# One residual subtraction per chunk moved from VectorE to GpSimd in the low-frequency projections, with one semaphore for each channel tile

## The chip, the cores and the metric

The kernel is one program on the 8 cores of one Trainium2 chip. Each core has five engines with an instruction queue of their own: TensorE (PE, with its weight loads shown as PEld), VectorE (DVE), ScalarE (ACT), GpSimd (POOL) and SyncE (SP, which only starts transfers here). They meet through semaphores. The metric is the device time of the slowest core in microseconds; 1652.12 us is the median of three runs before the change (1650.8 to 1656.86).

## The reference

The input `x` is (2, 384, 96, 96). Layer 0 normalises it by groups, projects it and attends in two ways: high heads inside 2x2 windows, low heads with keys and values from 2x2 means of the normalised input. Layer 1 is a displaced depthwise 5x5 convolution. Cut to what matters here:

```
xn = group_norm(x)                                   # 32 groups, per batch element
lofi:  q = xn @ Wl_q                                 # all 9216 tokens, 6 heads of 32
       xp = mean of xn over 2x2 windows              # 2304 tokens
       k, v = split(xp @ Wl_kv)
       out = softmax(q k^T / sqrt(32)) v @ Wl_proj + bl_proj
hifi:  the same inside each 2x2 window, with Wh_qkv, Wh_proj
x = x + concat(hifi, lofi)
x = x + displaced_depthwise_conv(group_norm(x), offset)
```

## The kernel before

Four cores work on one batch element. Two of them have the role HIGH (odd cores: window attention) and two the role LOW (even cores: low attention). All cores run one program, and each engine branches on its role. The stages are: group statistics (to about 70 us), then on a LOW core `low_projections` (about 71 to 203 us, the function that is changed), then attention with output projection, then the convolution. A LOW core ends last; an odd core ends near 580 us.

`low_projections` works in 6 chunks of 1536 tokens (loop variable `s`), and within a chunk in 3 channel tiles (`ct`, `CT` = 3) of 128 channels. To multiply in 16 bits without losing precision, each value is split into a high part and the rest:

- `xn` (named `lxn` in the trace): the normalised chunk in f32, one buffer per channel tile. VectorE makes it for chunk 0, ScalarE (`normalise`, L811) for the others.
- `xh` (`lxh`): its f16 copy, by ScalarE (`high_part`, L819), two buffers.
- `xl` (`lxl`): `xn - xh` in f16, by VectorE (`low_part`, L881), two buffers. This is the operation that the change moves for one tile of three.
- `pool4` (`pool`): the sum of the four tokens of a window, three additions of 128x384 per channel tile, so nine per chunk. VectorE makes them for chunk 0 (`first_sums`, L874), GpSimd for chunks 1 to 5 (`window_sums`, L857). It has one buffer.
- `ph`, `pl`: the same split of `pool4`, `ph` by ScalarE (L826), `pl` by VectorE (L886).

TensorE works through 9 units per chunk: five of `q` (`q main` 0 to 2, `q side` 0 and 1), then `k main`, `k side` and two of `v`. Each unit fills one PSUM bank of a ring of four. ScalarE moves the high half of a unit out (`move`, L797), and VectorE then the rest (`rest`, L894). Between them stand row maxima for the attention (`max_unit0` on TensorE, L765; `read_unit0` on VectorE, L899), with two buffers.

The order on each engine is written out by hand. `HIGH_BEHIND` and `LOW_BEHIND` say behind which unit `n` of chunk `s` the parts of chunk `s + 1` stand. GpSimd runs only the additions, chunk by chunk and tile by tile. The waits that matter:

- `window_sums(s, ct)` waits for `xn` of that tile and, since `pool4` has one buffer, for `pl` of chunk `s - 1` (`pool.wait_ge(pl_done, s)`).
- ScalarE's `pooled_high(s)` waits for all nine additions; on ScalarE it stands ahead of `high_part(s + 1, 0)` and of the `move` of unit 1.
- VectorE's `pooled_low(s)` waits for `ph` and stands behind the `rest` of unit 1.
- TensorE's first unit of a chunk waits for `xh` and `xl` of each channel tile just ahead of that tile's matmuls.
- ScalarE's `normalise(s, ct)` overwrites `xn`, so it waits for `xh`, `xl` and the additions of chunk `s - 1` in that tile.

In the HIGH role's `window_attention` GpSimd already does this subtraction for all three tiles (L469, tile `hxl`), in the same shape and types.

Of the kernel before, what the change touches and what calls it, by code (L numbers as in the profile page):

```python
# [547 lines left out]
def low_projections(nc, roles, x, x_ring, wh, wl, mean_rstd, q_dram, k_dram, v_dram, q_ring, k_ring, v_ring, max_split, step_value):  # L548
# [27 lines left out]
    LOW_BEHIND = {1: 0, 4: 1, 7: 2}  # L576
# [28 lines left out]
    with ExitStack() as ctx:  # L605
# [19 lines left out]
        x_loaded, xn_done, xh_done, xl_done = [sem(f"lx_loaded{i}") for i in range(2)], sem("lxn_done"), sem("lxh_done"), sem("lxl_done")  # L625
# [7 lines left out]
        def halves(s, kind, i):  # L633

            if kind == "q main":
                at = slice(i * BANK, (i + 1) * BANK)
                return q_main[:, 0, at], q_main[:, 1, at], BANK, 1 / W_UP
            if kind == "q side":
                at = slice(i * BANK, min((i + 1) * BANK, QSIDE))
                return q_side[:, 0, at], q_side[:, 1, at], at.stop - at.start, 1 / W_UP  # L640
            k_st = k_main if kind == "k main" else k_side
            return k_st[:, s % 2, 0, :], k_st[:, s % 2, 1, :], k_st.shape[3], MEAN

# [70 lines left out]
        def _(pe):  # L714
            def unit(s, n):
# [21 lines left out]
                else:  # L737
# [9 lines left out]
                    for m, (ct, a, b) in enumerate(terms):  # L747
                        if n == 0 and m % 3 == 0:

                            pe.wait_ge(xh_done, CT * s + ct + 1)  # L750
                            pe.wait_ge(xl_done, CT * s + ct + 1)
# [25 lines left out]
        def _(act):  # L777
# [22 lines left out]
            def normalise(s, ct):  # L800
# [3 lines left out]
                act.wait_ge(xl_done, CT * (s - 1) + ct + 1)  # L804
# [39 lines left out]
        def _(pool):  # L844
# [14 lines left out]
            with pool.If(roles["gpsimd"] == LOW):  # L859
                nc.gpsimd.memset(k_ring[3 * D:3 * D + 2, :, :], step_value).then_inc(rows_set, 1)  # L860
                pool.wait_ge(rows_set, 1)
                for s in range(1, CHUNKS):
                    for ct in range(CT):
                        window_sums(s, ct)

        @block.vector
        def _(dve):
# [7 lines left out]

            def low_part(s, ct):

                dve.wait_ge(xh_done, CT * s + ct + 1)
                if s >= 2:
                    dve.wait_ge(unit_done, unit_no(s - 2, Q_UNITS[-1]) + 1)  # L880
                nc.vector.tensor_tensor(xl[:, s % 2, ct, :], xn[:, ct, :], xh[:, s % 2, ct, :], ALU.subtract).then_inc(xl_done, 1)  # L881
# [33 lines left out]
            with dve.If(roles["vector"] == LOW):  # L915
# [4 lines left out]
                for ct in range(CT):  # L920
                    low_part(0, ct)
                for ct in range(CT):
                    first_sums(ct)
                for s in range(CHUNKS):
                    for n in range(UNITS):
# [4 lines left out]
                        if n in LOW_BEHIND and s + 1 < CHUNKS:  # L930
                            low_part(s + 1, LOW_BEHIND[n])
# [909 lines left out]
```

## Time and profile before

| | |
|---|---|
| median of 3 runs | 1652.12 us (1650.8 to 1656.86) |
| the profiled execution, device time | 1649.38 us |
| its span, slowest core (core 2) | 1647.6 us |
| spans of the other LOW cores (0, 4, 6) | 1646.3, 1647.2, 1645.3 us |
| spans of the HIGH cores (1, 3, 5, 7) | 578.9 to 581.8 us |
| busy over the whole span: PE, DVE, ACT, POOL | 1492.7, 1399.8, 1197.5, 1351.8 us |

The profile is one execution, shown on its slowest core. The device time holds the span and 1.8 us around it, and lies 2.7 us under the median of the runs. A timeline row reads: start and length in us, engine, line, operation, output<-input, shapes, count; in brackets the idle time ahead of it and what ended it. Rows of several instructions are merged.

### The profile page before, as it was taken

Reading aid. Unit: us, or ns where it says so; the run is one execution under the profiler, and the core shown is the slowest. Engines: PE = TensorE matmul, PEld = TensorE weight load, DVE = VectorE, ACT = ScalarE, POOL = GpSimd, SP = SyncE. Lnnn points to the kernel's source line nnn. Section 1 sums busy time; section 2 is a strip of 40 time slices with the busy share of each in tenths; the row PEclk is TensorE's granted clock in tenths of the full one; section 3 lists DMA queues with packets and bytes.
Section 4 is the critical chain, followed back from the end, with each engine's and each line's share of the span. In section 5 each row is a group of like instructions: output and inputs, shape, how many; then the busy total and the mean of one; then the engine's idle time right before and its main releaser. Section 6 shows DMA issues by size and latency. Waiting matters only on the chain. (4 is left out here: it accounts for less than half of the span.)

```text
span 1647.6 us, 53260 instructions; the slowest of 8 cores (578.9 to 1647.6 us)
## 1 busy us (share of the span) xinstructions
PE 1492.7 (91%) x23474; PEld 763.1 (46%) x23474; DVE 1399.8 (85%) x1503; ACT 1197.5 (73%) x2188; POOL 1351.8 (82%) x661
## 2 busy tenths in 40 slices
PE   0078788999999999999999999999999999999868
PEld 0044433465444444444455584445444445443328
DVE  7678787999999899999999998999998999897354
ACT  2278466788888887888888887888888878788602
POOL 2257327899999999999999999999999999999700
PEclk9989989999999999999999999999999999999989
DMA  9757498889989899999998999999998989989886
GB/s 290 240 184 228 104 197 169 167 175 191 190 180 201 182 186 189 189 201 188 191 186 183 200 185 187 191 191 191 199 188 182 188 184 192 189 177 184 187 217 146
DMA packets 115129, 312.49 MB, mean 190 GB/s; under 512 B 53994, under 2 KB 66890, under 8 KB 113770
## 3 DMA queue, kind: packets, MB, share of 16 engines
q0 software_dynamic: 40896, 223.36, 68.3%
q1 hardware_dynamic: 72426, 82.99, 17.9%
q8 instruction: 186, 3.05, 0.7%
q10 hardware_dynamic: 1568, 2.66, 0.5%
q14 instruction: 53, 0.43, 0.1%
HBM read 57.81 MB, written 25.88 MB: 51 GB/s over the span
## 5 line engine op out<-in xcount | busy, mean ns | idle before, releaser
L1491 DVE TENSOR_REDUCE part_max<-max_ps 128x1 f32<-128x1024 f32 x945 | 1117.6, 1216 | 111.8 <-PE max_ps L1244 104.6
L1354 ACT ACTIVATE probs<-score_ps 128x512 f32<-128x512 f32 x1944 | 1044.9, 598 | 215.6 <-PE score_ps L1259 214.2
L1427 POOL TENSOR_TENSOR prob_sum<-prob_sum,probs 128x1536 f32<-128x1536 f32 x247 | 954.7, 3865 | 13.4 <-DMA probs<-probs 7.7
L1259 PE MATMUL score_ps<-q_ring,k_ring 98*32 98x512 f16 x7776 | 664.2, 381 | 18.9 <-DMA q_ring<-maxima 17.8
L1244 PE MATMUL max_ps<-k_ring,q_ring 96*32 96x512 f16 (+1 forms) x8400 | 588.8, 360 | 10.4 <-DVE part_max L1491 5.0
L1270 PE MATMUL out_ps<-probs,v_ring 128*32 128x384 f32 x5184 | 541.0, 487 | 0.1
L1259 PEld LDWEIGHTS score_ps<-q_ring,k_ring 98*32 98x32 f16 x7776 | 229.2, 96 | 322.8 <-issue 119.8
L1408 POOL DMA_DIRECT2D probs<-probs x284 | 314.7, 1151 | 53.2 <-PE out_ps L1270 48.6
L1244 PEld LDWEIGHTS max_ps<-k_ring,q_ring 96*32 96x32 f16 x8400 | 245.4, 97 | 229.5 <-issue 65.6
L1270 PEld LDWEIGHTS out_ps<-probs,v_ring 128*32 128x32 f32 x5184 | 172.6, 110 | 108.1 <-issue 2.1
L1427 POOL TENSOR_TENSOR prob_sum<-probs 128x1536 f32<-128x1536 f32 x36 | 126.9, 3526 | 21.1 <-issue 21.0
L1435 POOL TENSOR_TENSOR o_norm<-out_sb,recip 128x384 f32<-128x384 f32 x36 | 54.4, 1511 | 12.2 <-DMA attention_out<-o_norm 11.5
L1369 ACT ACTIVATE sum_sb<-score_ps 128x384 f32<-128x384 f32 x35 | 17.2, 491 | 54.5 <-PE score_ps L1279 54.5
L260 PE MATMUL g_ps<-mean_sq,to_g 128*32 128x2 f32 x6 | 0.5, 191 | 61.2 <-DVE mean_sq L215 61.2
L857 POOL TENSOR_TENSOR pool<-lxn 128x384 f32<-128x384 f32 x15 | 21.8, 1455 | 40.3 <-DVE pl L886 35.1
L753 PE MATMUL lring_ps<-lxh,wh 128*128 128x512 f16 (+2 forms) x126 | 33.0, 356 | 18.7 <-ACT lxh L819 15.4
L857 POOL TENSOR_TENSOR pool<-pool,lxn 128x384 f32<-128x384 f32 x30 | 43.9, 1464 | 2.4
L204 DVE BATCH_NORM_STATS2 gn_stats<-pieces 128x6 f32<-128x512 f32 x54 | 32.8, 679 | 11.0 <-DMA pieces<-x 11.0
L881 DVE TENSOR_TENSOR lxl<-lxn,lxh 128x1536 f16<-128x1536 f32 x18 | 36.2, 2020 | 1.6 <-ACT lxh L819 1.6
L1279 PE MATMUL score_ps<-prob_sum,ones 128*32 128x384 f32 x280 | 30.0, 500 | 8.0 <-POOL prob_sum L1427 8.0
L1465 DVE STREAM_TRANSPOSE sum_t<-sum_sb 128x384 f32<-128x384 f32 x36 | 20.5, 569 | 19.2 <-ACT sum_sb L1369 10.5
L1476 DVE STREAM_TRANSPOSE recip<-recip_t 128x384 f32<-128x384 f32 x36 | 20.4, 568 | 18.0 <-ACT recip_t L1380 18.0
(146 smaller groups left out, 761.8 us busy)
## 6 DMA issues: line engine op xcount, KB each, us to landing
probs<-probs POOLq DMA_DIRECT2D x284, 768.0 KB, 7.8
x_ring<-x SPq DMA_DIRECT2D x18, 768.0 KB, 6.7
pieces<-x SPq DMA_DIRECT2D x8, 1536.0 KB, 23.7
q_ring<-q_parts SPq DMA_DIRECT2D x96, 96.0 KB, 6.2
attention_out<-o_norm SPq DMA_DIRECT2D x36, 192.0 KB
probs<-attention_out SPq DMA_DIRECT2D x5, 1152.0 KB, 15.0
q_parts<-q_main SPq DMA_DIRECT2D x12, 384.0 KB, 4.2
xb<-x_mine SPq DMA_DIRECT2D x24, 144.0 KB, 4.6
```

What stands on the lines that cost most here:

```text
L204: nc.vector.bn_stats(stats[:, ct, at:at + 6], pieces[:, n % BUFS, i * STAT:(i + 1) * STAT])\
L753: last = nc.tensor.matmul(ring_ps[row:row + rows, bank, 0:width], (wh, wl)[a][:, ct, col + first:col + first + rows], src[b][:, ct, at:at ...
L857: nc.gpsimd.tensor_tensor(pool4[:, ct, :], first, view[:, i], ALU.add).then_inc(summed, 1)
L881: nc.vector.tensor_tensor(xl[:, s % 2, ct, :], xn[:, ct, :], xh[:, s % 2, ct, :], ALU.subtract).then_inc(xl_done, 1)
L1244: last = nc.tensor.matmul(max_ps[strip * D:(strip + 1) * D, b, to:to + n], q_ring[0:3 * D, t % SLOTS, col:col + D], k_ring[0:3 * D, t // C ...
L1259: last = nc.tensor.matmul(score_ps[strip * D:(strip + 1) * D, n % SCORE_BANKS, :], k_ring[0:3 * D + 2, t // CHUNKS % 2, col:col + D], q_ri ...
L1270: last = nc.tensor.matmul(out_ps[quarter * D:(quarter + 1) * D, 0:QUARTER], v_ring[:, t // CHUNKS % 2, kb * D:(kb + 1) * D], slot(t, kb)[: ...
L1354: nc.scalar.activation(probs[:, kb % RING, at:at + BANK], score_ps[:, n % SCORE_BANKS, :], ACT.Exp, scale=SCALE).then_inc(drained, 1)
L1408: pool.dma_start(slot(t, 2 * pair), slot(t, 2 * pair + 1), accum_op=ALU.add).then_inc(paired[turn % 3], 16)
L1427: nc.gpsimd.tensor_tensor(whole, first, slot(t, 2 * pair), ALU.add).then_inc(adds_done, 1)
L1435: nc.gpsimd.tensor_tensor(o_norm[:, :], out_sb[:, t % 2, :], recip[:, :], ALU.mult).then_inc(o_ready, 1)
L1491: nc.vector.tensor_reduce(out, src, AX.X, ALU.max).then_inc(last_read if ends_tile(g) else max_read, 1)
```

## The change

`LOW_BEHIND` loses its middle entry, so VectorE no longer makes `xl` of channel tile 1. A new constant `POOL_LOW = 1` names that tile. `low_part` moves out of VectorE's block and takes the engine as an argument. GpSimd calls it once ahead of its loop for chunk 0 and then behind the additions of tile 1 in each chunk. The one counter `xl_done` becomes three, one per tile, since two engines now count; the waits of TensorE and ScalarE name the tile's own.

```diff
-    LOW_BEHIND = {1: 0, 4: 1, 7: 2}
+    LOW_BEHIND = {1: 0, 7: 2}
+    POOL_LOW = 1
...
-        ... xl_done = ..., sem("lxl_done")
+        ... xl_done = ..., [sem(f"lxl_done{ct}") for ct in range(CT)]
...
+        def low_part(engine, tensor_tensor, s, ct):
+
+            engine.wait_ge(xh_done, CT * s + ct + 1)
+            if s >= 2:
+                engine.wait_ge(unit_done, unit_no(s - 2, Q_UNITS[-1]) + 1)
+            tensor_tensor(xl[:, s % 2, ct, :], xn[:, ct, :], xh[:, s % 2, ct, :], ALU.subtract).then_inc(xl_done[ct], 1)
...
-                            pe.wait_ge(xl_done, CT * s + ct + 1)
+                            pe.wait_ge(xl_done[ct], s + 1)
...
-                act.wait_ge(xl_done, CT * (s - 1) + ct + 1)
+                act.wait_ge(xl_done[ct], s)
...
                 pool.wait_ge(rows_set, 1)
+                low_part(pool, nc.gpsimd.tensor_tensor, 0, POOL_LOW)
                 for s in range(1, CHUNKS):
                     for ct in range(CT):
                         window_sums(s, ct)
+                        if ct == POOL_LOW:
+                            low_part(pool, nc.gpsimd.tensor_tensor, s, ct)
...
                 for ct in range(CT):
-                    low_part(0, ct)
+                    if ct != POOL_LOW:
+                        low_part(dve, nc.vector.tensor_tensor, 0, ct)
...
                         if n in LOW_BEHIND and s + 1 < CHUNKS:
-                            low_part(s + 1, LOW_BEHIND[n])
+                            low_part(dve, nc.vector.tensor_tensor, s + 1, LOW_BEHIND[n])
```

GpSimd's queue from the start of `low_projections`, before (`pool` are the window sums, `lxl` the low part):

```order
L860 MEMSET k_ring 2x4608
L857 TENSOR_TENSOR pool<-lxn 128x384 [waits pl_done,lxn_done,rows_set]
L857 TENSOR_TENSOR pool<-pool,lxn 128x384 [waits pool_summed] x2
L857 TENSOR_TENSOR pool<-lxn 128x384 [waits pl_done,lxn_done]
L857 TENSOR_TENSOR pool<-pool,lxn 128x384 [waits pool_summed] x2
```

The same place now:

```order
L868 MEMSET k_ring 2x4608
L650 TENSOR_TENSOR lxl<-lxn,lxh 128x1536 [waits lxh_done,rows_set]
L865 TENSOR_TENSOR pool<-lxn 128x384 [waits pl_done,lxn_done]
L865 TENSOR_TENSOR pool<-pool,lxn 128x384 [waits pool_summed] x2
L865 TENSOR_TENSOR pool<-lxn 128x384 [waits pl_done,lxn_done]
L865 TENSOR_TENSOR pool<-pool,lxn 128x384 [waits pool_summed] x2
L650 TENSOR_TENSOR lxl<-lxn,lxh 128x1536 [waits lxh_done]
L865 TENSOR_TENSOR pool<-lxn 128x384 [waits pl_done,lxn_done]
```

One subtraction stands ahead of all additions and one between the additions of tile 1 and tile 2 of every chunk.

VectorE's queue in chunk 1, from `low_part` of tile 1 to the last row maxima, before (`part` are the row maxima, `k_main` and `k_side` the rests of those units):

```order
L894 SCALAR_TENSOR_TENSOR q_side<-lring_ps,q_side 128x256 [waits lact_evac]
L881 TENSOR_TENSOR lxl<-lxn,lxh 128x1536 [waits lunit_done,lxh_done]
L899 TENSOR_REDUCE part<-max_ps 128x2 [waits max0_filled]
L894 SCALAR_TENSOR_TENSOR k_main<-lring_ps,k_main 128x384 [waits lact_evac]
L899 TENSOR_REDUCE part<-max_ps 128x2 [waits max0_filled]
L894 SCALAR_TENSOR_TENSOR k_side<-lring_ps,k_side 128x192 [waits lact_evac]
L881 TENSOR_TENSOR lxl<-lxn,lxh 128x1536 [waits lunit_done,lxh_done]
```

And now:

```order
L898 SCALAR_TENSOR_TENSOR q_side<-lring_ps,q_side 128x256 [waits lact_evac]
L903 TENSOR_REDUCE part<-max_ps 128x2 [waits max0_filled]
L898 SCALAR_TENSOR_TENSOR k_main<-lring_ps,k_main 128x384 [waits lact_evac]
L903 TENSOR_REDUCE part<-max_ps 128x2 [waits max0_filled]
L898 SCALAR_TENSOR_TENSOR k_side<-lring_ps,k_side 128x192 [waits lact_evac]
L650 TENSOR_TENSOR lxl<-lxn,lxh 128x1536 [waits lunit_done,lxh_done]
```

The subtraction of tile 1 is gone from VectorE's queue; that of tile 2 keeps its place.

## Rows read from the trace of the kernel before

**Rows 1.** Spans: core, us from first to last instruction, TensorE clock.

```profile
core 2: 1647.6 us, clock 0.982
```

**Rows 2.** Windows, core 2: PE, PEld, DVE, ACT, POOL busy (x), PEclk, DMA.

```profile
160.00:180.00 20.00, 17.59 (x138) 9.56 (x136) 17.41 (x20) 15.40 (x20) 14.27 (x11) 1.00 0.51 152
```

**Rows 3.** Timeline, GpSimd, core 2, chunks 1 to 5.

```profile
94.10 2.35 POOL L857 TENSOR_TENSOR pool<-lxn 128x384 f32<-128x384 f32 x1 [18.87 <-DVE pl L886]
...
112.80 2.38 POOL L857 TENSOR_TENSOR pool<-lxn 128x384 f32<-128x384 f32 x1 [5.19 <-DVE pl L886]
...
132.19 2.39 POOL L857 TENSOR_TENSOR pool<-lxn 128x384 f32<-128x384 f32 x1 [5.84 <-DVE pl L886]
...
150.92 2.38 POOL L857 TENSOR_TENSOR pool<-lxn 128x384 f32<-128x384 f32 x1 [5.19 <-DVE pl L886]
153.38 2.09 POOL L857 TENSOR_TENSOR pool<-pool,lxn 128x384 f32<-128x384 f32 x2
...
156.49 3.47 POOL L857 TENSOR_TENSOR pool<-pool,lxn 128x384 f32<-128x384 f32 x2
...
160.99 3.47 POOL L857 TENSOR_TENSOR pool<-pool,lxn 128x384 f32<-128x384 f32 x2
169.64 2.38 POOL L857 TENSOR_TENSOR pool<-lxn 128x384 f32<-128x384 f32 x1 [5.19 <-ACT lxn L811]
```

**Rows 4.** Timeline, ScalarE, core 2, end of chunk 3 and start of chunk 4.

```profile
157.38 1.46 ACT L819 CAST lxh<-lxn 128x1536 f16<-128x1536 f32 x1
...
163.69 0.60 ACT L797 ACTIVATE q_main<-lring_ps 128x512 f16<-128x512 f32 x1 [1.17 <-PE lring_ps L753]
164.49 1.15 ACT L826 CAST ph<-pool 128x1152 f16<-128x1152 f32 x1 [0.21 <-POOL pool L857]
...
166.92 0.59 ACT L797 ACTIVATE q_main<-lring_ps 128x512 f16<-128x512 f32 x1
```

**Rows 5.** Timeline, VectorE, core 2, same stretch.

```profile
150.69 1.75 DVE L881 TENSOR_TENSOR lxl<-lxn,lxh 128x1536 f16<-128x1536 f32 x1
...
155.62 2.41 DVE L881 TENSOR_TENSOR lxl<-lxn,lxh 128x1536 f16<-128x1536 f32 x1
...
160.41 2.12 DVE L881 TENSOR_TENSOR lxl<-lxn,lxh 128x1536 f16<-128x1536 f32 x1
...
167.54 0.69 DVE L894 SCALAR_TENSOR_TENSOR q_main<-lring_ps,q_main 128x512 f16<-128x512 f32 x1 [2.54 <-ACT q_main L797]
168.15 1.35 DVE L886 TENSOR_TENSOR pl<-pool,ph 128x1152 f16<-128x1152 f32 x1
```

**Rows 6.** Line L469, core 1 (role HIGH): duration ns min/median/max, start us.

```profile
L469 POOL TENSOR_TENSOR hxl<-hxn,hxh x18: 3082/4902/6215, 68.1 to 372.6; 128x1536 f16<-128x1536 f32 x18
```

**Rows 7.** Timeline, VectorE, core 2, chunk 0.

```profile
78.58 5.09 DVE L881 TENSOR_TENSOR lxl<-lxn,lxh 128x1536 f16<-128x1536 f32 x3
83.58 0.55 DVE L874 TENSOR_TENSOR pool<-lxn 128x384 f32<-128x384 f32 x1
```

**Rows 8.** Timeline, ScalarE, core 2, chunk 0 and start of chunk 2.

```profile
77.64 2.84 ACT L819 CAST lxh<-lxn 128x1536 f16<-128x1536 f32 x2
...
88.91 1.15 ACT L826 CAST ph<-pool 128x1152 f16<-128x1152 f32 x1 [0.82 <-DVE pool L874]
...
127.04 1.14 ACT L826 CAST ph<-pool 128x1152 f16<-128x1152 f32 x1
```

**Rows 9.** Timeline, TensorE, core 2, behind idle times.

```profile
94.07 0.48 PE L753 MATMUL lring_ps<-ph,wh 128*128 128x384 f16 x1 [2.52 <-DVE pl L886]
...
115.84 0.82 PE L765 MATMUL max_ps<-k_ring,q_ring 96*128 96x384 f16 x2 [4.50 <-DVE part L899]
...
187.00 0.32 PE L753 MATMUL lring_ps<-ph,wh 128*128 128x384 f16 x1 [2.20 <-DVE pl L886]
```

**Rows 10.** Windows, core 2, columns as in rows 2.

```profile
115.80:121.30 5.50, 5.46 (x29) 2.99 (x31) 5.50 (x7) 1.85 (x3) 5.27 (x5) 0.51 1.02 355
...
187.00:190.00 3.00, 3.00 (x31) 1.88 (x32) 3.00 (x5) 0.64 (x2) 0.00 (x0) 1.00 0.36 55
```

More of the change, by code:

```diff
@@ L624, in low_projections @@
         max0_ps = ctx.enter_context(nc.psum_tensor("max0_ps", [LANES, 2, 2, BANK], f32))
-        x_loaded, xn_done, xh_done, xl_done = [sem(f"lx_loaded{i}") for i in range(2)], sem("lxn_done"), sem("lxh_done"), sem("lxl_done")
+        x_loaded, xn_done, xh_done, xl_done = [sem(f"lx_loaded{i}") for i in range(2)], sem("lxn_done"), sem("lxh_done"), [sem(f"lxl_done{ct}") for ct in range(CT)]
         summed, ph_done, pl_done = sem("pool_summed"), sem("ph_done"), sem("pl_done")
@@ L874, in first_sums @@
                     nc.vector.tensor_tensor(pool4[:, ct, :], first, view[:, i], ALU.add).then_inc(summed, 1)
[L876 to L881, printed above, removed]
             def pooled_low(s):
```

## The prediction

> **What bounds the kernel now.** I read the cores first. Core 2, a LOW core, ends last at 1647.6 us [rows 1], and no odd core comes near it, so only what happens on a LOW core counts. The changed function runs there from about 71 to 203 us, and all that follows on the core follows in the order of its own queues. So I take a shift of the end of this stage as a shift of the whole time, one to one; that is an assumption, and the last part says how it would show.
>
> Next the busy times within the stage. In the 20 us from 160 on, PE is busy for 17.59, DVE for 17.41, ACT for 15.40 and POOL for 14.27 us [rows 2]. By these shares VectorE looks like an engine to relieve and GpSimd like the one with room. Shares do not say what ends a wait, so the timelines come next, engine by engine, for one steady chunk.
>
> GpSimd begins the additions of chunk 4 at 150.92, after 5.19 us idle that `pl` ended [rows 3]. It works without a pause until the last pair ends at 160.99 + 3.47 = 164.46. ScalarE starts `ph` at 164.49, after an idle time that GpSimd ended, then makes `xh` of tile 0 and moves unit 1 from 166.92 [rows 4]. VectorE had been idle for 2.54 us for that move; it makes the rest at 167.54, then `pl` from 168.15 to 169.50 [rows 5]. GpSimd starts the next chunk at 169.64 [rows 3]. (That row names ScalarE's `xn`, but `pl` ends 0.14 us ahead of it, as in the other chunks.) This is a closed ring: 13.54 us of additions and 5.18 us of `ph`, `xh`, move, rest and `pl`. It sets the period: from 94.10 to 112.80 are 18.70 us, from 132.19 to 150.92 are 18.73, from 150.92 to 169.64 are 18.72 [rows 3]. GpSimd's idle 5.19 us is its own turn in the ring, in which it cannot start: `pool4` has one buffer. So GpSimd, the engine with the lowest share, is on the path for all its busy time, and VectorE, at 17.41 of 20 us, waits for it.
>
> One period differs: 112.80 to 132.19 is 19.39 us. There `ph` starts at 127.04 with no idle time ahead [rows 8], later than the additions allow (112.80 + 13.54 = 126.34). ScalarE had to wait for TensorE, which began again at 115.84 after 4.50 us idle [rows 9] and was granted 0.51 of its clock in the next 5.5 us [rows 10], about 1.2 instead of 2.4 GHz. This period is bound by TensorE, with 0.65 to 0.69 us over the ring.
>
> **What one subtraction costs on each engine.** On VectorE it takes 1.75 us when nothing stands in its way, and 2.41 and 2.12 us for tiles 1 and 2 [rows 5]. On GpSimd the same shape and types run on the odd cores: 3.08 us at least, 4.90 us in the median, 6.22 at most [rows 6]. I take 3.08 as the price alone, and show next that what is above it is waiting for VectorE.
>
> In the trace before, the two engines do not run these operations side by side. A pair of additions takes 2.09 us when VectorE is at other work (from 153.38), and 3.47 us when an `xl` subtraction falls into it (from 156.49 and from 160.99) [rows 3, 5]. The first addition, which starts 0.23 us behind the subtraction of 150.69, takes 2.38 us; the subtraction ends at 152.44, and 2.38 us is reached 0.86 us later [rows 3, 5]. In turn VectorE's 2.41 is 0.66 above 1.75, about the part of an addition that was still under way. So one waits for the other, and each `xl` on VectorE costs GpSimd 3.47 - 2.09 = 1.38 us: three of them are 4.14 of the 13.54 us. VectorE gets its turn in the gap after one addition, not after all of them. The odd cores' median of 4.90 us is then 3.08 plus one such wait.
>
> The Trainium skill has a rule for this: by "SBUF — State Buffer", section "Who interferes with whom", a VectorE `tensor_tensor` with both inputs in SBUF and a GpSimd operation that reads SBUF take a shared port pair in turn, and the later one waits for the whole of the earlier one. By that rule the trace agrees (2.38 beside about 1 us for an addition). By it no microsecond is won by running the two subtractions of different tiles at once, so the first chunk below gets longer by 1.4 us; were the two only to slow each other a little, it would get shorter by about as much, and the whole sum would be near 6.7 us.
>
> **The change, part by part.** *Chunks 1 to 5, GpSimd's queue.* Five subtractions are added between the additions of tile 1 and tile 2. What is queued behind each are three additions, and ScalarE's `ph` waits for the last of them; so the whole of it is on the ring: + 3.08, and 0.05 for one more step between instructions. VectorE's subtraction of tile 1 is gone, and with it one wait of GpSimd: - 1.38. The others stay: tile 0's falls into the first addition as before. Tile 2's can start when its `xh` is there, at 157.38 + 1.46 = 158.84 [rows 4]. The additions of tile 0 end at 153.38 + 2.09 = 155.47 [rows 3], the three of tile 1, now unhindered at 2.09 / 2 = 1.04 each, at about 158.6. So GpSimd's subtraction is under way from 158.6 to 161.7, VectorE's waits until then and ends at 163.4, and the third set of additions starts behind it. If VectorE should win by those 0.2 us, the order turns round and the sum is the same. So each ring grows by 3.08 + 0.05 - 1.38 = 1.75 us. There are five rings, begun at 94.10, 112.80, 132.19, 150.92 and 169.64 [rows 3], the last of which ends in `ph` of chunk 5. Four of them: 7.0 us. In the ring from 112.80, bound by TensorE the new length is 18.72 + 1.75 = 20.47, against 19.39 before: 1.08 us.
>
> *The 1.75 to 2.41 us that VectorE gets back.* They go into its wait for unit 1 (2.54 us in rows 5), which grows instead. Worth nothing.
>
> *The new waits of TensorE and ScalarE on tile 1.* TensorE's first unit of the next chunk gets `xl` of tile 1 at 161.7 and of tile 2 at 163.4. Before, it had the latter at 160.41 + 2.12 = 162.53 [rows 5] and the unit's move began at 163.69 [rows 4]; now 0.88 later, at 164.57, and 0.6 long. `ph` behind it can start at 165.2, while the additions end at 164.46 + 1.75 = 166.21: hidden, with 1.0 us to spare. If that cover were gone, each further 1 us there would cost 1 us per ring. ScalarE's `normalise` of tile 1 comes at the far side of the ring and finds the semaphore set.
>
> *Chunk 0.* Today VectorE makes the three subtractions in 5.09 us from 78.58, 1.70 each, and goes straight on to the sums at 83.58 [rows 7], which `ph` at 88.91 waits for [rows 8]: VectorE is the path. `xh` of tile 1 is ready at 77.64 + 1.42 = 79.06 [rows 8], in the middle of VectorE's tile 0 (to 80.28). So GpSimd runs tile 1 from 80.28 to 83.36, VectorE's tile 2 waits for it and ends at 85.06, where it ended at 83.67. The change is 3.08 - 1.70 = + 1.4 us. The memset ahead of it on GpSimd is over before.
>
> *The semaphores.* Three counters for one: the same number of increments and waits. Nothing. No transfer is moved; SP's queue is as before.
>
> *The clock.* TensorE's idle times grow by the 1.75 us that the ring gains, less the 0.88 by which its own first unit gets late: 0.9 us. Before, 2.52 and 4.50 us of idle were followed by half the clock and 2.20 us was not (1.00 in the 3 us from 187.00) [rows 9, 10]. Inside the chunks slow matmuls are covered, since the ring is now 1.08 us above the slow one. The one at 187.00 is not covered, as the last units behind it run at TensorE's pace; 3.4 to 5.5 us at half speed would cost 1.7 to 2.7 us. Bounds 0 and 2.7; This idle time grows from 2.20 to 3.1, past the 2.52 that once was enough; but it is one case against another, so I take 0, keep the rest for the range, and lean to the upper half of it.
>
> **Sum.** 1.4 + 4 x 1.75 + 1.08 = 9.5 us. On the profiled execution: 1649.4 + 9.5 = 1658.9 us. The median of the runs lies 2.7 us above that execution, so the forecast is 1652.1 + 9.5 = 1661.6 us, 0.6% slower. Ends of the price: below, if VectorE's tile 2 subtraction slips behind the last addition in every ring, 3.13 - 2.76 = 0.37 per ring, in all some 3 us (1655); above, if each GpSimd subtraction costs 4.90 us instead of 3.08, 5 x 1.8 + 9.5 = 18.6 us (1670.7).
>
> **Rivals.** *GpSimd has room, no change (1652).* For it: 5.19 us idle per chunk is more than 3.08. Against it: every one of these idle times is ended by `pl`, which itself waits for GpSimd's last addition. It would also be the outcome if the moved instruction did not run on GpSimd, but the order shows that it does. 8%.
>
> *VectorE is the bound (1642).* At 17.41 of 20 us, 5 x 1.75 us saved in the chunks and 1.7 in chunk 0 would give 10.4 us less, 1652.1 - 10.4 = 1641.7. The point from which it decides is where that wait for unit 1 is zero: a VectorE that arrives later than ScalarE's move would set the ring. Against it: it waits 2.54 us per ring. 4%.
>
> *Same mechanism, half absorbed (1657).* The ring grows less, about 0.9 us, because VectorE's last subtraction falls partly behind the additions or because TensorE's slow period moves. 5 x 0.9 + 0.5 = 5 us. 14%.
>
> *The waits pile up (1669).* The price goes to 4.90 us, or TensorE, clocked down by longer idle times, becomes the bound of every ring as it was once at 19.39: 16 to 18 us more. For it: the odd cores' median. Against it: there is just one VectorE subtraction left to collide with. 10%.
>
> The forecast itself has 64%, with a range of its own from 1658 to 1665.
>
> **How the numbers follow.** A measurement of this kernel tells a change from none at about 0.5%, or 8.3 us, so the line is at 1660.4 us. The forecast is 1.2 us above it: of its 64% I put 52 above and 12 below. With the piled-up case that is 62% slower; the half absorbed and the no-change case with those 12 are 34% within 0.5%; the VectorE case is the 4% faster. The range that leaves out 2 in 10 is 1654.5 to 1668.
>
> **What would show it.** Right, if in the changed profile GpSimd's first addition of one chunk follows that of the last by 20.4 to 20.6 us, the subtraction on GpSimd is 3.08 us long when free, `ph` starts within 0.1 us of the last addition in all five chunks, and VectorE's wait for unit 1 is longer than 2.54 us. In chunk 0 VectorE's two subtractions with the gap should end near 85 us. Wrong, if `ph` has idle time that TensorE ended, if VectorE's tile 2 subtraction stands behind the additions, or if the periods stay at 18.7 us. A span that is longer by another amount than the stage would say that the shift is not passed on one to one.

## The result and the profile after

The changed kernel takes 1664.22 us in the median of four runs (1659.01 to 1665.94), beside 1651.47 us for the kernel before, now also in four runs. The ratio is 1.0065, with a 95% interval from 1.0034 to 1.0096: 0.65% slower, which is 10.7 us, with an interval from about 6 to 16 us. It is taken over all runs and is not the quotient of the two medians, which lie 12.75 us apart. The forecast was 1661.6 us, in a range from 1654.5 to 1668.

All ratios here leave out the runs in which one die (four of the cores) was held at a lower clock and took over 1% longer.

The profiled execution took 1659.01 us. Core 0 ends last; core 2 did before, at 1647.6 us [rows 1]:

```profile
core 0: 1657.2 us, clock 0.982
```

The other LOW cores have spans from 1655.5 to 1656.6 us.

The first thing to look at is the length of the stage, not the span: a core reaches it at a time of its own (68.73 us here on core 0, 71.78 before on core 2). I take it from VectorE's first memset of `low_projections` to its first memset of the attention stage. On cores 0, 2, 4, 6 that was 135.6, 134.1, 134.1, 134.0 us before and is 145.1, 144.4, 143.7, 145.1 us now: 10.1 us more by the means (144.6 and 134.5). So nearly all of the difference of the time is made in the changed function.

GpSimd's timeline on core 0, chunk 4 and the beginning of chunk 5 (columns as in rows 3), answers to rows 3:

```profile
153.93 2.38 POOL L865 TENSOR_TENSOR pool<-lxn 128x384 f32<-128x384 f32 x1 [5.19 <-DVE pl L890]
156.39 2.09 POOL L865 TENSOR_TENSOR pool<-pool,lxn 128x384 f32<-128x384 f32 x2
158.43 1.00 POOL L865 TENSOR_TENSOR pool<-lxn 128x384 f32<-128x384 f32 x1
159.51 2.08 POOL L865 TENSOR_TENSOR pool<-pool,lxn 128x384 f32<-128x384 f32 x2
161.54 3.10 POOL L650 TENSOR_TENSOR lxl<-lxn,lxh 128x1536 f16<-128x1536 f32 x1
164.61 2.51 POOL L865 TENSOR_TENSOR pool<-lxn 128x384 f32<-128x384 f32 x1
167.19 2.08 POOL L865 TENSOR_TENSOR pool<-pool,lxn 128x384 f32<-128x384 f32 x2
174.45 2.38 POOL L865 TENSOR_TENSOR pool<-lxn 128x384 f32<-128x384 f32 x1 [5.18 <-DVE pl L890]
```

The idle time ahead of the first addition is the same 5.19 us as in rows 3. GpSimd's own part is longer: 169.27 - 153.93 = 15.34 us, where it was 13.54. The pair of tile 1 takes 2.08 us, as VectorE's subtraction no longer falls into it, and the subtraction takes 3.10 us. From one first addition to the next are 20.52 us, 1.80 more than the 18.72 of rows 3. This distance is called a ring from here on.

VectorE in the same stretch:

```profile
161.90 4.36 DVE L650 TENSOR_TENSOR lxl<-lxn,lxh 128x1536 f16<-128x1536 f32 x1 [0.71 <-ACT lxh L827]
...
172.35 0.69 DVE L898 SCALAR_TENSOR_TENSOR q_main<-lring_ps,q_main 128x512 f16<-128x512 f32 x1 [3.76 <-ACT q_main L805]
```

Its subtraction of tile 2 begins 0.36 us behind GpSimd's of tile 1 and is recorded at 4.36 us instead of 1.75: it waits 2.6 us for its turn, and GpSimd's next addition then waits for it (2.51 instead of 1.00). What VectorE was relieved of shows up as a longer wait for unit 1: 3.76 us, where rows 5 have 2.54.

ScalarE and TensorE in ring 1 and in that stretch, first ScalarE:

```profile
107.25 0.60 ACT L805 ACTIVATE q_main<-lring_ps 128x512 f16<-128x512 f32 x1 [6.11 <-PE lring_ps L761]
107.75 1.14 ACT L834 CAST ph<-pool 128x1152 f16<-128x1152 f32 x1
...
167.25 0.60 ACT L805 ACTIVATE q_main<-lring_ps 128x512 f16<-128x512 f32 x1 [2.14 <-PE lring_ps L761]
169.30 1.15 ACT L834 CAST ph<-pool 128x1152 f16<-128x1152 f32 x1 [1.45 <-POOL pool L865]
```

```profile
104.50 0.58 PE L761 MATMUL lring_ps<-lxh,wh 128*128 128x512 f16 x1 [5.98 <-POOL lxl L650]
...
123.75 0.38 PE L761 MATMUL lring_ps<-lxh,wh 128*128 128x512 f16 x1 [1.02 <-POOL lxl L650]
125.37 0.38 PE L761 MATMUL lring_ps<-lxh,wh 128*128 128x512 f16 x1 [0.81 <-DVE lxl L650]
...
193.59 0.48 PE L761 MATMUL lring_ps<-ph,wh 128*128 128x384 f16 x1 [3.26 <-DVE pl L890]
```

At 169.30 `ph` is released by GpSimd, after 1.45 us in which ScalarE had nothing else to do: in a steady chunk TensorE's new waits for GpSimd's and VectorE's subtractions (1.02 and 0.81 us) are hidden. In two places TensorE's waits are not hidden. At 104.50, in the first ring, it had waited 5.98 us for the low part of tile 1; the additions of that ring ended at 107.45, but `ph` came at 107.75, behind a move that waited for TensorE until 107.25. At 193.59 it had waited 3.26 us for the last `pl`, where rows 9 have 2.20. These two windows on core 0 (columns as in rows 2) show what followed:

```profile
104.40:108.00 3.60, 3.50 (x10) 1.34 (x11) 0.12 (x1) 0.75 (x2) 2.89 (x3) 0.57 0.22 45
...
192.00:195.50 3.50, 1.91 (x7) 0.91 (x8) 3.50 (x5) 0.00 (x0) 0.00 (x0) 0.62 0.03 7
```

The granted clock is 0.57 and 0.62, near the lower of its two levels. On core 0 the stage adds up like this, beside core 2 before, on which the prediction was worked out. Rings are counted between first additions, and the last one from the first addition to `ph`:

| part | before (core 2) | after (core 0) | difference | predicted |
|---|---|---|---|---|
| chunk 0, first subtraction to the sums | 5.00 | 6.23 | + 1.2 | + 1.4 |
| ring 1 | 18.70 | 20.64 | + 1.9 | + 1.75 |
| ring 2 | 19.39 | 20.52 | + 1.1 | + 1.08 |
| rings 3 and 4 | 37.45 | 41.04 | + 3.6 | + 3.5 |
| ring 5 to `ph` | 13.57 | 15.36 | + 1.8 | + 1.75 |
| `ph` of chunk 5 to the attention stage | 22.69 | 23.99 | + 1.3 | 0 |
| sum | | | + 10.9 | + 9.5 |

On core 2 ring 1 takes 21.29 us and the last part 22.69; each core has its own share of the two parts that hang on TensorE. On core 0 itself the stage grew by less, from 135.6 to 145.1 us, as it had one ring of 20.88 us before.

### The profile page after: what moved, and what is told of

It reads as the page before. It is cut to its first block and busy times, and to the rows that moved or that the text cites. A ratio compares the mean times of both kernels' runs of the same rounds, so it can differ in the third digit from the quotient of the medians.

```text
span 1657.2 us, 53261 instructions; the slowest of 8 cores (579.9 to 1657.2 us)
## 1 busy us (share of the span) xinstructions
PE 1494.2 (90%) x23474; PEld 773.9 (47%) x23474; DVE 1396.1 (84%) x1497; ACT 1197.7 (72%) x2188; POOL 1366.2 (82%) x667
## 3 DMA queue, kind: packets, MB, share of 16 engines
q1 hardware_dynamic: 72426, 82.99, 17.8%
## 5 line engine op out<-in xcount | busy, mean ns | idle before, releaser
L1264 PE MATMUL score_ps<-q_ring,k_ring 98*32 98x512 f16 x7776 | 668.1, 382 | 16.7 <-DMA q_ring<-maxima 12.4
L1264 PEld LDWEIGHTS score_ps<-q_ring,k_ring 98*32 98x32 f16 x7776 | 233.2, 96 | 318.2 <-issue 121.6
L1249 PEld LDWEIGHTS max_ps<-k_ring,q_ring 96*32 96x32 f16 x8400 | 249.8, 97 | 225.1 <-issue 64.5
L1413 POOL DMA_DIRECT2D probs<-probs x284 | 310.5, 1135 | 51.6 <-PE out_ps L1275 49.6
L865 POOL TENSOR_TENSOR pool<-lxn 128x384 f32<-128x384 f32 x15 | 27.9, 1861 | 33.0 <-DVE pl L890 22.4
L898 DVE SCALAR_TENSOR_TENSOR q_main<-lring_ps,q_main 128x512 f16<-128x512 f32 x18 | 12.4, 686 | 27.9 <-ACT q_main L805 27.9
L819 ACT ACTIVATE lxn<-x_ring,shift,mean_rstd 128x768 f32<-128x768 f32 x30 | 31.2, 1093 | 6.3 <-DVE pool L885 6.3
```

The source lines that it names most:

```text
L819: ins = nc.scalar.activation(dst[:, dy], src[:, dy], ACT.Identity, bias=shift[:, ct:ct + 1], scale=mean_rstd[:, ct, 1:2])
L1249: last = nc.tensor.matmul(max_ps[strip * D:(strip + 1) * D, b, to:to + n], q_ring[0:3 * D, t % SLOTS, col:col + D], k_ring[0:3 * D, t // C ...
L1264: last = nc.tensor.matmul(score_ps[strip * D:(strip + 1) * D, n % SCORE_BANKS, :], k_ring[0:3 * D + 2, t // CHUNKS % 2, col:col + D], q_ri ...
L1413: pool.dma_start(slot(t, 2 * pair), slot(t, 2 * pair + 1), accum_op=ALU.add).then_inc(paired[turn % 3], 16)
```

## The experiments

Each kernel differs from the kernel before or the changed kernel as its diff says; the diffs are cut to the lines that matter. "Stage" is the length defined above, on cores 0, 2, 4, 6, and "last part" the time from `ph` of chunk 5 to the attention stage. All ratios are to the kernel before, whose stage is 134.5 us in the mean.

**Three counters alone.** The kernel before, with one counter per channel tile:

```diff
-xl_done = sem("lxl_done")
+xl_done = [sem(f"lxl_done{ct}") for ct in range(CT)]
-pe.wait_ge(xl_done, CT * s + ct + 1)
+pe.wait_ge(xl_done[ct], s + 1)
```

> VectorE makes all three low parts as before; only the counter is split into one per channel tile. Theory (ring through GpSimd): period between GpSimd's first additions stays 18.7 us, stage (from VectorE's first memset to the next stage's) 134.1 us, ratio 1.000. Rival (the split counters or the extra waits cost the time): near 1.0065 and a stage of about 144 us.

Ratio 0.9994 (0.9972 to 1.0015), stage 134.3, 134.1, 135.0, 137.2 us, rings mostly 18.7 us. The split counters cost nothing that can be told from noise, at most some 2.5 us by the interval. The loss comes with the subtraction on GpSimd.

**The change from chunk 2 on.** The changed kernel, with the low part of tile 1 of chunks 0 and 1 back on VectorE, at its old places:

```diff
-low_part(pool, nc.gpsimd.tensor_tensor, 0, POOL_LOW)
-if ct == POOL_LOW:
+if ct == POOL_LOW and s >= 2:
...
+if n == 4 and s == 0:
+    low_part(dve, nc.vector.tensor_tensor, 1, POOL_LOW)
```

> The change, but the low part of tile 1 of chunks 0 and 1 is back on VectorE; GpSimd makes it for chunks 2 to 5. Theory: chunk 0 gets back 1.2 us, the first ring 1.9 to 2.6 us (to about 18.7), rings 3 to 5 stay at 20.5, the slow clock behind the last pl stays. Stage about 141 us, 3 to 3.5 us under the changed kernel, ratio 1.0045. Rival (the first two chunks carry most of the loss, by TensorE's 6 us wait and slow clock): stage near 136 us, ratio 1.001.

Ratio 1.004 (1.0022 to 1.0058), stage 142.2, 142.1, 143.1, 140.6 us. GpSimd on core 2:

```profile
94.84 2.35 POOL L865 TENSOR_TENSOR pool<-lxn 128x384 f32<-128x384 f32 x1 [18.87 <-DVE pl L889]
...
113.53 2.38 POOL L865 TENSOR_TENSOR pool<-lxn 128x384 f32<-128x384 f32 x1 [5.18 <-DVE pl L889]
...
121.14 3.10 POOL L650 TENSOR_TENSOR lxl<-lxn,lxh 128x1536 f16<-128x1536 f32 x1
...
134.04 2.38 POOL L865 TENSOR_TENSOR pool<-lxn 128x384 f32<-128x384 f32 x1 [5.18 <-DVE pl L889]
```

The first ring is back at 18.69 us, the second, with the subtraction, at 20.51. This shows that the extra time of ring 1 came with the subtraction there, and that most of the loss is in the steady rings: 7.5 us of stage remain of 10.1, 6.1 of them from ring 2 to `ph` of chunk 5 and 1.4 in the last part. The last part took 22.7 to 25.2 us on these four cores, where all four had 22.7 before: TensorE's low clock after the last `pl` comes and goes. It explains 0.7 of the 1 us by which the stage is longer than I expected.

**GpSimd subtracts twice.** In chunks 2 to 5 of the changed kernel the same subtraction stands twice:

```diff
 if ct == POOL_LOW:
+    if s >= 2:
+        ... nc.gpsimd.tensor_tensor(xl[...], xn[...], xh[...], ALU.subtract).then_inc(first_of_two, 1)
+        pool.wait_ge(first_of_two, s - 1)
     low_part(pool, nc.gpsimd.tensor_tensor, s, ct)
```

> The changed kernel with GpSimd making the low part of tile 1 twice, one behind the other, in chunks 2 to 5 (the same values, one extra subtraction per chunk). It doubles the suspected cost. Theory (all that GpSimd does between its first and last addition is on the ring): rings 2 to 5 grow by 3.08 + 0.08 = 3.15 us, from 20.52 to 23.7, ph stays within 0.1 us of the last addition; stage 157 us, 12.6 us above the changed kernel, ratio 1.014. Rival (a part of GpSimd's time is absorbed): less than 2 us per ring.

Ratio 1.0115 (1.009 to 1.0139, from only two runs of this kernel), stage 156.7, 156.8, 156.7, 158.2 us. GpSimd and ScalarE on core 2:

```profile
141.04 2.39 POOL L866 TENSOR_TENSOR pool<-lxn 128x384 f32<-128x384 f32 x1 [5.44 <-DVE pl L896]
...
148.66 3.10 POOL L879 TENSOR_TENSOR lxl<-lxn,lxh 128x1536 f16<-128x1536 f32 x1
151.84 4.48 POOL L651 TENSOR_TENSOR lxl<-lxn,lxh 128x1536 f16<-128x1536 f32 x1
...
164.89 2.38 POOL L866 TENSOR_TENSOR pool<-lxn 128x384 f32<-128x384 f32 x1 [5.48 <-DVE pl L896]
```

```profile
159.22 0.60 ACT L806 ACTIVATE q_main<-lring_ps 128x512 f16<-128x512 f32 x1 [7.00 <-PE lring_ps L762]
159.71 1.14 ACT L835 CAST ph<-pool 128x1152 f16<-128x1152 f32 x1
```

The ring on core 2 is 23.85 us, 3.3 more than 20.52. GpSimd's own part, from 141.04 to the end of its last addition at 159.41, is 18.37 us, 3.03 more than 15.34, so nothing of the second subtraction is absorbed. The other 0.3 us are TensorE's: `ph` starts at 159.71 and not within 0.1 us of the last addition, as I had expected, because the move ahead of it waited for TensorE, which had waited 5.58 us for the low part that the second subtraction finishes. The two paths lie close together here. VectorE's one subtraction now falls between the two of GpSimd, which shows in the 4.48 us of the second, 1.38 over 3.10, while the next addition takes 0.99 us: it changes its place and hardly its price.

**The low part of tile 1 left out.** The kernel before leaves out that subtraction in chunks 1 to 5, on every engine, so that its result is not the reference's; the empty buffer is set to zero once:

```diff
-LOW_BEHIND = {1: 0, 4: 1, 7: 2}
+LOW_BEHIND = {1: 0, 7: 2}
-pe.wait_ge(xl_done, CT * s + ct + 1)
+pe.wait_ge(xl_done[ct], 1 if ct == 1 else s + 1)
```

> The kernel before with the low part of tile 1 of chunks 1 to 5 left out on every engine (the tile keeps what chunk 0 wrote, or zeros, so its output differs there). This gives the price of one VectorE subtraction as a wait of GpSimd. Theory (the two engines take turns, GpSimd is on the ring): ring 18.73 - 1.38 = 17.35 us, additions 12.15 us instead of 13.54, five rings or 6 us less, unless TensorE holds the ring at 17.4 or above; against the changed kernel the whole rest, 3.1 us per ring, is the subtraction on GpSimd. Rival (no turns; the slow additions have another cause, and VectorE's saved time is worth nothing): ring stays 18.7.

Ratio 0.9985 (0.9971 to 1.0), stage 134.0, 131.4, 133.7, 135.5 us. The first ring shows the mechanism, but the 6 us of gain are not there: the stage is 0.8 us shorter in the mean. GpSimd, ScalarE and a window (columns as in rows 2) on core 2:

```profile
94.72 2.35 POOL L859 TENSOR_TENSOR pool<-lxn 128x384 f32<-128x384 f32 x1 [18.87 <-DVE pl L888]
...
112.03 2.38 POOL L859 TENSOR_TENSOR pool<-lxn 128x384 f32<-128x384 f32 x1 [5.19 <-DVE pl L888]
...
117.60 2.07 POOL L859 TENSOR_TENSOR pool<-pool,lxn 128x384 f32<-128x384 f32 x2
...
131.31 2.38 POOL L859 TENSOR_TENSOR pool<-lxn 128x384 f32<-128x384 f32 x1 [7.06 <-DVE pl L888]
```

```profile
163.28 0.60 ACT L799 ACTIVATE q_main<-lring_ps 128x512 f16<-128x512 f32 x1 [0.33 <-PE lring_ps L755]
163.77 1.14 ACT L828 CAST ph<-pool 128x1152 f16<-128x1152 f32 x1
```

```profile
153.50:158.00 4.50, 4.50 (x33) 2.37 (x32) 2.94 (x6) 1.52 (x4) 4.26 (x6) 0.66 1.00 351
```

The pair takes 2.07 us instead of 3.47, and ring 1 takes 17.31 us, 1.39 less than 18.70: that confirms what one VectorE subtraction costs GpSimd. But ring 2 takes 19.28 us with 7.06 us idle, and in ScalarE's timeline `ph` follows a move that waited for TensorE, which was granted 0.66 of its clock in the window ahead, behind a stall. The later rings take 18.8 us on core 2 and 18.5 to 20.3 us on the others; I read them as bound by TensorE's stalls and the low clock behind them. So VectorE's relief alone brought next to nothing in this order of work, even where it cost GpSimd nothing. It is no limit of TensorE as such: further down rings of 16.7 us run with its clock at 1.00.

**Behind tile 2.** The changed kernel with the subtraction at the end of GpSimd's work for a chunk:

```diff
                     for ct in range(CT):
                         window_sums(s, ct)
-                        if ct == POOL_LOW:
-                            low_part(pool, nc.gpsimd.tensor_tensor, s, ct)
+                    low_part(pool, nc.gpsimd.tensor_tensor, s, POOL_LOW)
```

> The changed kernel with GpSimd's subtraction behind the additions of tile 2, at the end of its queue for the chunk, so that ph does not wait for it in the queue. Theory: the additions end 12.2 us behind their start and the low part of tile 1 at 15.3; TensorE's first unit ends 1.3 to 1.5 us later and ScalarE moves it ahead of ph, so ph starts near 17.5 and the ring is 22 to 23 us: slower than the changed kernel by about 2 us per ring, ratio 1.012 to 1.014. Rival (only what stands ahead of the last addition counts): ring 17.4, ratio 0.996.

Ratio 1.0217 (1.0153 to 1.0281, from three runs; the profiled one took 1674.55 us), stage 158.6, 159.3, 159.4, 158.6 us. GpSimd, TensorE and ScalarE on core 2:

```profile
155.95 3.09 POOL L650 TENSOR_TENSOR lxl<-lxn,lxh 128x1536 f16<-128x1536 f32 x1
167.57 2.38 POOL L865 TENSOR_TENSOR pool<-lxn 128x384 f32<-128x384 f32 x1 [8.54 <-DVE pl L889]
```

```profile
159.18 0.58 PE L761 MATMUL lring_ps<-lxh,wh 128*128 128x512 f16 x1 [5.51 <-POOL lxl L650]
```

```profile
161.93 0.60 ACT L805 ACTIVATE q_main<-lring_ps 128x512 f16<-128x512 f32 x1 [6.93 <-PE lring_ps L761]
162.43 1.14 ACT L834 CAST ph<-pool 128x1152 f16<-128x1152 f32 x1
```

The ring is 23.7 us. The sums were ready at 155.99, but `ph` stands behind unit 0's move on ScalarE, and that unit waited 5.5 us for the low part of tile 1 and then ran at the lower clock (0.50 granted from 159.2 to 162.2 us; 0.58 us for this matmul, where at full clock 0.38 are recorded). The direction is as expected; the ring is 0.7 us above the range I gave, and the time is above it by 0.8% of the whole. Now TensorE's wait is the bound: the place in the middle that the change chose is the better of the two.

**Two buffers for the sums.** `pool4` gets a second buffer, so GpSimd waits for `pl` of two chunks ago, in the kernel before and in the changed kernel:

```diff
-pool4 = sb("pool4", [LANES, CT, WIN])
+pool4 = sb("pool4", [LANES, 2, CT, WIN])
-pool.wait_ge(pl_done, s)
+if s >= 2:
+    pool.wait_ge(pl_done, s - 1)
+else:
+    pool.wait_ge(summed, (WN - 1) * CT)
...
```

> The kernel before with two buffers for the window sums, so that GpSimd need not wait for pl of the chunk before. Theory: the ring is opened; GpSimd's first addition no longer follows pl, and the period falls from 18.7 to what TensorE and VectorE need, 16.5 to 17.5 us; stage 126 to 130 us, 5 to 9 us faster, ratio 0.995. Rival (GpSimd's idle time is slack and the ring is not what bounds): period stays at 18.7, ratio 1.000.

> The changed kernel with two buffers for the window sums. Theory: GpSimd's 15.3 us per chunk are no longer on a ring and fit into a period of about 17 us, so the moved subtraction costs nothing there: rings as in the experiment on the kernel before or up to 1 us shorter, only chunk 0's 1.2 us and some of the first ring's wait stay; within 2 us of that experiment, ratio to the kernel before 0.995 to 0.997. Rival (the loss is TensorE's wait for the low part of tile 1, which GpSimd makes late): still 6 to 10 us slower than that experiment, ratio about 1.000 or above.

The kernel before: ratio 0.9978 (0.9964 to 0.9993), stage 129.5, 131.3, 128.6, 130.1 us. The changed kernel: ratio 1.0003 (0.9986 to 1.002), stage 132.7, 132.3, 136.6, 134.0 us. GpSimd with the change and two buffers, core 2:

```profile
132.36 2.41 POOL L868 TENSOR_TENSOR pool<-lxn 128x384 f32<-128x384 f32 x1 [3.14 <-ACT lxn L819]
...
136.88 3.11 POOL L650 TENSOR_TENSOR lxl<-lxn,lxh 128x1536 f16<-128x1536 f32 x1
```

No idle time of GpSimd is ended by `pl` any more. The change costs 4.0 us of stage by the means (133.9 - 129.9) instead of 10.1, and 3.1 without core 4, whose TensorE was granted only 0.76 to 0.81 of its clock from 90 us on in this profile (the others 0.88 to 1.00): most of the loss needs the single buffer. The expectation of "within 2 us" missed, and so did the one of 5 to 9 us for the kernel before (its stage gained 4.6 us, its time 3.6). What I had not seen is a second ring behind the first, read from ScalarE's and GpSimd's order and this wait; no kernel with two buffers for `xn` was run: `xn` has one buffer too. The additions of tile 1 wait for ScalarE's `xn` (3.14 us idle), which stands behind `ph` of the chunk before; then come the subtraction and the additions of tile 2, and `ph` again. GpSimd's subtraction is on that ring as well. With two buffers and without the change, `ph` mostly stood right behind the move of unit 0 (on core 2 ScalarE waited 1.97 us for the load of x in one ring, and for TensorE in others).

**The high part of tile 0 earlier.** The kernel before, with ScalarE's `high_part(s + 1, 0)` right behind `normalise(s + 1, 0)`, ahead of the move of unit 0:

```diff
-HIGH_BEHIND = {0: ("x", 0), 1: ("h", 0), 2: ("x", 1), ...
+HIGH_BEHIND = {0: ("x", 0), 2: ("x", 1), ...
     normalise(s + 1, ct)
+    if ct == 0:
+        high_part(s + 1, 0)
```

> The kernel before with ScalarE's high part of tile 0 ahead of the move of unit 0 instead of between ph and the move of unit 1. Theory: 1.37 us leave the ring, which falls from 18.73 to 17.4 us; stage 128 us, 5 to 6 us faster, ratio 0.9965. Rival (TensorE or ScalarE holds the ring at 18 or above): ratio 0.998 to 1.000.

Ratio 0.9983 (0.9959 to 1.0006), stage 133.4, 132.0, 129.3, 133.0 us. GpSimd and ScalarE on core 4:

```profile
109.14 2.38 POOL L859 TENSOR_TENSOR pool<-lxn 128x384 f32<-128x384 f32 x1 [3.82 <-DVE pl L888]
...
126.50 2.38 POOL L859 TENSOR_TENSOR pool<-lxn 128x384 f32<-128x384 f32 x1 [3.82 <-DVE pl L888]
...
146.00 2.38 POOL L859 TENSOR_TENSOR pool<-lxn 128x384 f32<-128x384 f32 x1 [5.93 <-DVE pl L888]
```

```profile
138.10 2.09 ACT L811 ACTIVATE lxn<-x_ring,shift,mean_rstd 128x768 f32<-128x768 f32 x2 [1.94 <-DMA x_ring<-x]
```

Where nothing else interferes, the idle time is 3.82 us instead of 5.19 and the ring 17.36 us: 1.37 less, as expected. The next ring has 19.5 us, because ScalarE waits for the load of x. So the ring was shortened by what it should be, but of the four distances between first additions one on core 4 and three on each other core are longer, 17.8 to 19.9 us, which I read as the loads and TensorE. The stage is 2.6 us shorter in the mean, not 5 to 6, and the time cannot be told from no change.

**Tile 0 on GpSimd instead.** GpSimd makes the low part of tile 0, ahead of the additions, in the time in which it waits for `pl`; chunk 0 is all on VectorE again. Once with ScalarE's order as before, once with the early high part:

```diff
-    LOW_BEHIND = {1: 0, 7: 2}
-    POOL_LOW = 1
+    LOW_BEHIND = {4: 1, 7: 2}
+    POOL_LOW = 0
...
+                        if ct == POOL_LOW:
+                            low_part(pool, nc.gpsimd.tensor_tensor, s, ct)
                         window_sums(s, ct)
```

> The low part of tile 0 on GpSimd ahead of the additions, with ScalarE's order as before. Theory: the high part of tile 0 ends at 2.5 us behind the last addition, GpSimd's subtraction 3.1 us later, so pl waits about 1.9 us for its turn; the first addition no longer waits for VectorE, 1.38 us less: ring 19.2 to 19.3 us, stage 136 to 137 us, ratio 1.002. Rival (GpSimd's idle time takes the subtraction for nothing): ring 17.4 us. Second rival (each subtraction on GpSimd costs 1.8 us as in the change): 20.5 us.

> The kernel of the early high part, with the low part of tile 0 instead of tile 1 on GpSimd, ahead of the additions, in the time in which GpSimd waits for pl. Chunk 0 stays on VectorE. Theory: GpSimd starts it when the additions end and needs 3.1 us; pl on VectorE, with both inputs in SBUF, waits 0.6 to 0.9 us for it, and 1.38 us of the first addition's wait are gone: ring 16.7 to 17.2 us, where TensorE may hold it; stage 126 to 128 us, ratio 0.995. Rival (any subtraction on GpSimd lengthens the ring by 1.7 us): ring 19 us, ratio 1.000 or above.

> The same program as the experiment with tile 0's low part on GpSimd and the early high part, once more in more rounds, since its first profile showed one die disturbed. Theory: rings without a wait for x at 16.6 to 16.9 us on all four LOW cores, the others at 18 to 21 us with a wait of ScalarE for the load of x; ratio 0.9948 within 0.002. Rival (the first figure came from few undisturbed runs): ratio 0.998 or above.

With ScalarE's order as before: ratio 1.0015 (1.0005 to 1.0025), stage 138.4, 138.4, 138.5, 138.7 us, rings 19.3 to 19.5. The stage is 1.5 us above the range I gave; the last part took 24.1 to 24.4 us on all four cores instead of 22.7. VectorE and GpSimd on core 2 of that kernel:

```profile
151.87 3.27 DVE L889 TENSOR_TENSOR pl<-pool,ph 128x1152 f16<-128x1152 f32 x1
```

```profile
150.81 3.11 POOL L650 TENSOR_TENSOR lxl<-lxn,lxh 128x1536 f16<-128x1536 f32 x1 [2.63 <-ACT lxh L827]
155.28 1.00 POOL L865 TENSOR_TENSOR pool<-lxn 128x384 f32<-128x384 f32 x1 [1.36 <-DVE pl L889]
```

`pl` takes 3.27 us instead of 1.35: its turn comes when GpSimd is done, 1.92 us later. The first addition is free of VectorE (1.00 us). So even in GpSimd's idle time the subtraction is not free, since the operation that ends that idle time is one that must take turns with it.

With the early high part GpSimd starts earlier: the rings that nothing disturbs take 16.58 to 16.7 us, as expected. The two studies of this same kernel gave 0.9948 (0.9926 to 0.9969, from only two runs of it) and 0.997 (0.9946 to 0.9994, from eight), so it is faster than the kernel before by 0.3 to 0.5%, and than the changed kernel by more; the second study missed the 0.002 that I allowed it by a hair. The stage took 129.2, 129.4, 129.1, 128.9 us in the second, 5.3 us less than before. What holds the other rings I read as the load of x; no run moved the loads. GpSimd on core 4 of the second:

```profile
102.49 3.10 POOL L650 TENSOR_TENSOR lxl<-lxn,lxh 128x1536 f16<-128x1536 f32 x1
...
139.85 3.10 POOL L650 TENSOR_TENSOR lxl<-lxn,lxh 128x1536 f16<-128x1536 f32 x1 [3.71 <-ACT lxh L827]
```

In the second row GpSimd waited 3.71 us for ScalarE, whose waits for x on that core came to 5.3 us in all, 4.0 the longest.

**The same with two buffers for the sums.**

> The kernel with tile 0's low part on GpSimd and the early high part, with two buffers for the window sums as well. Theory: with rings of 16.6 to 16.9 us the single buffer no longer bounds alone; the loads of x and TensorE do, so stage 124 to 130 us and a ratio within 0.002 of the same kernel with one buffer (0.9948). Rival (the buffer is still the bound): 2 us or more faster.

Ratio 0.9968 (0.9956 to 0.9981), stage 127.3, 126.4, 130.9, 129.4 us, against 129.2 with one buffer. The second buffer gives next to nothing once the ring is at 16.7 us, as expected. That the bound has moved to the loads and to TensorE fits ScalarE's waits for x, 2.8 to 5.4 us in one ring of each core, but was not tested.

The stage and the time go together over all these kernels. By the means, the stage was 4.6 us shorter with two buffers and the time 3.6; 10.1 longer with the change and the time 10.7; 22.6 longer with the doubled subtraction and the time 19. What the stage loses is passed on, within what the ratios can tell; the kernel with the subtraction behind tile 2 lies highest, with 24.5 us of stage and 36 us of time, whose interval begins at 25.

## Why the prediction was right, and where it was not

**What bounds.** Right: GpSimd, with the lowest share of busy time, is on the path for all of it, but for 0.3 us in ring 1. `pl` ends its idle time in the changed profile, doubling the subtraction gives 3.3 us per ring, and opening the buffer takes most of the loss away. The rival in which its idle 5.19 us take the subtraction is refuted, and so is VectorE as the bound: the kernel without tile 1's low part is not some 9 us faster but 0 to 5.

**The price on the ring.** 3.08 + 0.05 - 1.38 = 1.75 us was forecast and 1.80 measured in rings 3 to 5. Both terms were confirmed apart: the subtraction takes 3.10 us, and a ring without VectorE's subtraction is 1.39 us shorter. The small rest is in tile 2's turn, which costs GpSimd 1.51 us now (2.51 - 1.00) and cost 1.38 before. By the Trainium skill's "SBUF — State Buffer", section "Who interferes with whom", the second of two such operations waits for the whole of the first. By that rule the trace agrees, as VectorE's subtraction is recorded at 4.36 us when GpSimd's is under way.

**Chunk 0.** + 1.4 forecast, + 1.2 measured, by the mechanism described: the two engines work one after the other. This shows in the records of core 0, where GpSimd's subtraction is recorded at 4.01 us, behind VectorE's first, and VectorE's second at 4.37 us, behind GpSimd's:

```profile
76.21 4.01 POOL L650 TENSOR_TENSOR lxl<-lxn,lxh 128x1536 f16<-128x1536 f32 x1 [4.03 <-ACT lxh L827]
```

```profile
75.53 1.75 DVE L650 TENSOR_TENSOR lxl<-lxn,lxh 128x1536 f16<-128x1536 f32 x1
77.47 4.37 DVE L650 TENSOR_TENSOR lxl<-lxn,lxh 128x1536 f16<-128x1536 f32 x1 [0.19 <-ACT lxh L827]
81.76 0.55 DVE L885 TENSOR_TENSOR pool<-lxn 128x384 f32<-128x384 f32 x1
```

**TensorE's new wait: a step that failed in one ring.** The prediction found it hidden, with 1.0 us to spare, and that holds in rings 2 to 4 (1.45 us to spare, 0.9 on core 4); in ring 5 `ph` stands ahead of all units. It was worked out for a steady chunk. In chunk 0 there are no row maxima, and TensorE comes to the first unit of chunk 1 early, stands 6 us for the low part of tile 1, and goes on at the low clock (0.57 granted from 104.4 to 108 us). So the prediction's sign that `ph` starts within 0.1 us of the last addition in all five chunks fails in ring 1, where it is 0.3 us late. Ring 1 is 0.2 us over the forecast on cores 0, 4 and 6, and 0.8 on core 2, where unit 1's move waits for TensorE as well. The wait should have been worked out for the first ring too.

**The clock behind the last `pl`: a term mis-sized.** I took 0 from bounds of 0 and 2.7 us. The idle time was forecast at 3.1 us and measured at 3.26 us on cores 0 and 6 and 3.27 on core 2. On core 4 it was only 1.57, since TensorE had run the unit ahead of it at the lower clock (0.50 granted from 189 to 191 us) and finished later. On cores 0 and 6 half the clock followed and the last part took 24.0 and 24.1 us; on cores 2 and 4 it did not, and it took 22.7. So the term is 0 or 1.3 us here, 0.7 in the mean of the four cores. The prediction reasoned from the length of the idle time, and that does not decide: in the second study of the kernel with tile 0 on GpSimd 2.19 and 2.20 us were followed by 0.50 to 0.64 of the clock on three of four cores, where the kernel before kept 1.00 on all four behind 2.20 us [rows 9, 10].

**The sum.** 9.5 us was forecast; the stage grew by 10.1 and the time by 10.7. The two terms that hang on TensorE, which the sum held at nothing, are roughly the difference. That they stayed small is in part luck: in the kernel with tile 0 on GpSimd and ScalarE's old order the low clock behind the last `pl` cost all four cores 1.4 to 1.7 us. The case "half absorbed" is refuted: rings 3 to 5 each grew by 1.8, not 0.9. The case of piled-up waits did not come either, though its ingredient, a slow TensorE, is there in ring 1 and at the end.

## What to carry to other kernels

A share of busy time says nothing about an engine that stands on a ring of single buffers: follow the idle time to what ends it, and see whether that in turn waits for the engine. Before work is moved from VectorE to GpSimd, ask which two-input operations on SBUF run on VectorE meanwhile: in this kernel the two took turns, and running them side by side won nothing (chunk 0 went from 5.00 to 6.23 us). Work such a ring out for its first and its last turn as well, where the cover of the steady turns is missing.

## What was not expected of the hardware

An operation that waits for its turn at SBUF is recorded with the wait in its duration (1.75 us as 4.36, 1.35 as 3.27), and that wait is not shown as idle time ahead of it. In such a trace a long two-input operation on VectorE can be a sign of GpSimd's work beside it.

TensorE's clock after an idle time of the same length differs between cores: 3.26 us were followed by half the clock on cores 0 and 6 (0.52 to 0.56 in the next 3 us), and 3.27 us were not on core 2 (granted clock 1.00 from 195.5 to 199). Core 2 of the changed kernel:

```profile
197.12 0.32 PE L761 MATMUL lring_ps<-ph,wh 128*128 128x384 f16 x1 [3.27 <-DVE pl L890]
```

What decides between the two was not tried.
